# A GRU solved by sweeps: the share of the candidate formed from the complement of the update gate

## The edit

The sixteen-bit sweeps no longer form the update gate z. ScalarE's sigmoid of it, its third of the tile and its semaphore go. VectorE forms the share as (keep - 1) * candidate, that is, -z * candidate, by `scalar_tensor_tensor` in place of `tensor_tensor`, as the 32-bit sweeps do, and the scan subtracts the share in all sweeps. The reset gate and keep get tiles of their own.

```diff
-        g_rz16 = sb("g_rz16", [128, NCH, 3, CH], F16)
-        g_keep16 = g_rz16[:, :, 2, :]
+        g_r16 = sb("g_r16", [128, NCH, CH], F16)
+        g_keep16 = sb("g_keep16", [128, NCH, CH], F16)
...
                         act.wait_ge(g_z_pre, s + 1)
-                        if rough:
-                            act.activation(g_rz16[:, s, 1, :], g_pre(s, 1), ACT.Sigmoid).then_inc(g_z_ready, 1)
                         act.activation(keep[:, s, :], g_pre(s, 1), ACT.Sigmoid, scale=-1.0).then_inc(g_keep_ready, 1)
...
                         act.wait_ge(g_z_pre, s + 1)
-                        if k < rough:
-                            act.activation(g_rz16[:, j, 1, :], g_pre(j, 1), ACT.Sigmoid).then_inc(g_z_ready, 1)
                         act.activation(keep[:, j, :], g_pre(j, 1), ACT.Sigmoid, scale=-1.0).then_inc(g_keep_ready, 1)
...
-                    dve.tensor_tensor(g_rh16[k % 2][:, j, :], g_rz16[:, j, 0, :],
+                    dve.tensor_tensor(g_rh16[k % 2][:, j, :], g_r16[:, j, :],
                                       g_rough[(k - 1) % 3][:, j * CH:(j + 1) * CH], ALU.mult).then_inc(g_rh_ready, 1)
...
                     if k < rough:
-                        dve.wait_ge(g_z_ready, s + 1)
-                        dve.wait_ge(g_cand_ready, s + 1)
-                        dve.tensor_tensor(g_new16[:, j, :], g_rz16[:, j, 1, :], g_cand16[:, j, :],
-                                          ALU.mult).then_inc(g_new_ready, 1)
+                        keep, cand, new = g_keep16[:, j, :], g_cand16[:, j, :], g_new16[:, j, :]
                     else:
-
-                        kept(dve, s)
-                        dve.wait_ge(g_cand_ready, s + 1)
-                        dve.scalar_tensor_tensor(out=g_share(j), in0=g_keep[:, j, :], scalar=1.0, in1=g_share(j),
-                                                 op0=ALU.subtract, op1=ALU.mult).then_inc(g_new_ready, 1)
+                        keep, cand, new = g_keep[:, j, :], g_share(j), g_share(j)
+                    kept(dve, s)
+                    dve.wait_ge(g_cand_ready, s + 1)
+                    dve.scalar_tensor_tensor(out=new, in0=keep, scalar=1.0, in1=cand,
+                                             op0=ALU.subtract, op1=ALU.mult).then_inc(g_new_ready, 1)
...
                     dve.tensor_tensor_scan(h[:, j * CH + 1:(j + 1) * CH + 1], keep[:, j, :], new,
                                            h[:, j * CH:j * CH + 1] if j else 0.0, ALU.mult,
-                                           ALU.add if k < rough else ALU.subtract).then_inc(g_h_ready, 1)
+                                           ALU.subtract).then_inc(g_h_ready, 1)
```

More of the change, by code:

```diff
@@ L285, in recurrent_kernel @@
         g_r_pre, g_z_pre, g_keep_ready = sweep_sem("g_r_pre"), sweep_sem("g_z_pre"), sweep_sem("g_keep_ready")
-        g_r_ready, g_z_ready = sweep_sem("g_r_ready"), sweep_sem("g_z_ready")
+        g_r_ready = sweep_sem("g_r_ready")
         g_rh_ready, g_cand_pre, g_cand_ready = sweep_sem("g_rh_ready"), sweep_sem("g_cand_pre"), sweep_sem("g_cand_ready")
@@ L580, in gru @@
                         k, j = k0 + s // NCH, s % NCH
-                        reset, keep = (g_rz16[:, j, 0, :], g_keep16) if k < rough else (g_r[:, j, :], g_keep)
+                        reset, keep = (g_r16[:, j, :], g_keep16) if k < rough else (g_r[:, j, :], g_keep)
                         act.wait_ge(g_r_pre, nth(s, k0, 1))
```

## The program it belongs to

```python
def step(h, xs):
    xzt, xrt, xht = xs
    z = jax.nn.sigmoid(xzt + h @ U_z + vz)
    r = jax.nn.sigmoid(xrt + h @ U_r + vr)
    hh = jnp.tanh(xht + r * h @ U + vh)
    h_new = (1.0 - z) * h + z * hh
    return (h_new, h_new)
```

## Where the time went without the edit

| | before |
|---|---|
| median of 3 runs | 123.42 us (123.35 to 124.5) |
| the profiled execution | 123.66 us |
| its span on the slowest core | 121.9 us |
| spans of the 8 cores | 121.1 to 121.9 us |
| VectorE busy | 109.0 us (89%) |
| ScalarE busy | 98.2 us (81%) |
| TensorE matmul busy | 109.5 us (90%) |
| granted clock of TensorE, by core | 0.998 to 1.000 |

### Profiler output for the unedited kernel

The page is one execution under the profiler, slowest core; times in us unless marked ns, Lnnn a source line. Parts: engine busy times, 40 slices in busy tenths (PEclk is TensorE's granted clock), DMA queues, the critical chain, the costliest instruction groups (busy, mean ns, idle before and its releaser), DMA issues.

```text
span 121.9 us, 3685 instructions; the slowest of 8 cores (121.1 to 121.9 us)
## 1 busy us (share of the span) xinstructions
PE 109.5 (90%) x1145; PEld 86.7 (71%) x1145; DVE 109.0 (89%) x427; ACT 98.2 (81%) x436; POOL 33.5 (27%) x89
## 2 busy tenths in 40 slices
PE   5889999999899999999968887888999899999992
PEld 1279889799565567998555444546887799888881
DVE  2899999999999999994469998999999999999883
ACT  4197999989999999855559999999999898764620
POOL 7500200003465554453300000001554455432000
PEclk9999999999999999999999999999999999999999
DMA  2427333304232000000000000000000000000000
GB/s 32 168 85 254 88 96 87 82 11 100 80 89 86 1 5 3 3 5 0 0 0 0 0 5 0 5 0 0 5 0 0 3 5 0 0 0 0 11 0 24
DMA packets 4101, 4.07 MB, mean 33 GB/s; under 512 B 232, under 2 KB 3696, under 8 KB 4080
## 3 DMA queue, kind: packets, MB, share of 16 engines
q1 hardware_dynamic: 3936, 3.74, 10.4%
q10 hardware_dynamic: 144, 0.08, 0.6%
HBM read 3.76 MB, written 0.07 MB: 31 GB/s over the span
## 4 chain that ended last, share of the span: by engine, by line
PE 32%; ACT 30%; DVE 23%; issue 8%; DMA 4%; DVEq 1%
PE ps L1101 32%; ACT l_tc L520 5%; ACT l_ifo L534 4%; DVE g_h L941 4%; DVE g_rough L941 4%; DMA wx_x<-in_wx_x 4%; ACT l_ifo L533 3%; ACT l_ifo L530 3%; ACT ps L526 3%; DVE l_c L749 3%; ACT g_rz L583 2%; ACT g_rz L586 2%; DVE g_new L917 2%; ACT g_rz L587 2%; ACT g_cand L570 2%
## 5 line engine op out<-in xcount | busy, mean ns | idle before, releaser
L468 POOL TENSOR_TENSOR l_h<-l_ifo,l_tc 128x128 f32<-128x128 f32 x26 | 12.0, 462 | 25.6 <-ACT l_tc L520 25.6
L1101 PE MATMUL ps<-warm_rhs 128*128 128x256 bf16 (+2 forms) x83 | 16.0, 309 | 1.5 <-POOL warm_rhs L425 1.5
L520 ACT ACTIVATE l_tc<-l_c 128x128 f32<-128x128 f32 (+1 forms) x52 | 16.8, 323 | 0.5
L490 POOL TENSOR_TENSOR g_rh<-g_r,g_h 128x128 f32<-128x128 f32 x24 | 11.1, 463 | 12.3 <-ACT g_r L583 12.3
L1101 PE MATMUL ps<-g_rough,gu_lead 128*128 128x128 f16 x64 | 11.1, 223 | 3.2 <-DVE g_rough L941 0.8
L941 DVE TENSOR_TENSOR_SCAN g_rough<-g_rz,g_rough,g_new 128x128 f16<-128x128 f16 x24 | 11.9, 497 | 0.5 <-ACT g_rz L587 0.3
L530 ACT ACTIVATE l_ifo<-ps 128x384 f16<-128x384 f32 x24 | 11.5, 479 | 0.0
L534 ACT ACTIVATE l_ifo<-ps 128x256 f32<-128x256 f32 x28 | 11.3, 404 | 0.0
L1101 PE MATMUL ps<-g_rh,rest 128*128 128x128 f32 x56 | 11.2, 282 | 0.0
L1101 PEld LDWEIGHTS ps<-g_rough,gu_lead 128*128 128x128 f16 x64 | 5.4, 97 | 7.9 <-DVE g_rough L941 7.3
L1101 PE MATMUL ps<-l_rough,wh_lead 128*128 128x128 f16 x96 | 10.9, 221 | 0.1
(11 more groups left out here) (200 smaller groups left out, 374.4 us busy)
## 6 DMA issues: line engine op xcount, KB each, us to landing
w<-in_W SPq DMA_DIRECT2D x8, 256.0 KB
rest<-in_rest SPq DMA_DIRECT2D x1, 768.0 KB, 5.2
wx_x<-in_wx_x SPq DMA_DIRECT2D x1, 320.0 KB, 4.3
wh<-in_Wh SPq DMA_DIRECT2D x1, 256.0 KB, 2.6
wx_x<-in_wx_x SPq DMA_DIRECT2D x1, 192.0 KB, 4.3
small<-in_small ACTq DMA_DIRECT2D x1, 80.0 KB, 4.0
out<-sums SPq DMA_DIRECT2D x1, 64.0 KB, 1.6
b<-in_b SPq DMA_DIRECT2D x1, 4.0 KB
```

Source lines behind the costliest of these rows:

```text
L468: pool.tensor_tensor(l_h[:, j * CH + 1:(j + 1) * CH + 1], l_ifo[:, j, 2, :], l_tc[:, j, :], ALU.mult).then_inc(l_exact_h_ready, 1)
L490: pool.tensor_tensor(g_rh[k % 2][:, j, :], g_r[:, j, :], states[:, j * CH:(j + 1) * CH], ALU.mult).then_inc(g_exact_rh_ready, 1)
L520: act.activation(tc[:, i, :], l_c[:, i * CH:(i + 1) * CH], ACT.Tanh).then_inc(l_tc_ready, 1)
L1101: return pe.matmul(out_, lhsT, rhs, start=start, stop=True, skip_group_check=True)
```

## A guess before measuring

The prediction took ScalarE and VectorE to be both full in the sixteen-bit sweeps, with VectorE still needing its 0.69 us a step. A longer share, 2.4 us, less 0.8 us of waits, made 1.6 us net: 125.0 us, between 123.5 and 125.9.

## Timing with the edit

The edit cost 1.2% of the run time.

| | before | after |
|---|---|---|
| median of 4 runs | 123.39 us (123.35 to 124.5) | 125.18 us (124.8 to 125.68) |
| ratio, 95% interval | | 1.012 (1.0066 to 1.0175) |
| the profiled execution | 123.66 us | 125.22 us |
| its span on the slowest core | 121.9 us | 123.5 us |
| ScalarE busy | 98.2 us, 436 instructions | 95.0 us, 404 instructions |

The kernel is slower by 1.2% (1.5% by the medians alone). ScalarE lost 32 instructions, VectorE none.

A forecast was written before the change was run, and what follows sets the result against it.

The forecast's parts named there:

- The bound: Sixteen-bit sweeps, 28 steady steps: ScalarE (0.695 us a step) and VectorE (0.69) both full; ScalarE falling 0.17 us gains little.
- The longer share: VectorE's share in the sixteen-bit sweeps: 207 ns becomes about 292, adding some 85 ns to 28 steps, 2.4 us.
- The subtraction in the scan: VectorE's scan in the sixteen-bit sweeps: subtracting the share instead of adding it costs nothing.
- The case that the prediction held against itself: VectorE's share: the sixteen-bit scalar operation keeps 207 ns, only small waits on ScalarE go, ending at 122.7 us.
- The time given back: VectorE's small waits on ScalarE at the stretch's start and end and each sweep's first chunk: 0.8 us come back.

## Review

### Why the prediction was right, and which of its terms were off

The main cause: VectorE sets the pace of the sixteen-bit sweeps, and its share instruction became 60 ns longer (267 ns in place of 207). With that instruction changed alone, and ScalarE's fourth activation left in, the kernel took 124.95 us against 123.35 for the kernel before, timed beside it; with the activation removed alone (the share kept a product, of keep and candidate) it took 122.95 us, ratio 0.9976 (0.9941 to 1.001). The full change took 125.18 us. From the first to the last sixteen-bit scan the four kernels take 22.31 us (before), 23.85 (share alone), 21.90 (activation alone) and 23.81 (both), and on every core the same within 0.04 us.

- **The bound was named rightly.** The prediction said that ScalarE and VectorE were both full at 0.69 us a step, so that taking 0.17 us from ScalarE would gain little. Removing the activation alone shortened the stretch by 0.41 us in the trace, where 28 steps of 0.17 us would have been 4.8. The chain of waits of the kernel before ran through ScalarE for the first part of the stretch, and that did not make ScalarE the bound: VectorE was as full, and the chain shows one of two.
- **The longer share was put too high.** The prediction took the 292 ns of the 32-bit form and added 85 ns a step, over 28 steps: 2.4 us. The trace shows 60 (267 ns against 207). Over the stretch the effect is clean between the two kernels in which ScalarE is light: 23.81 less 21.90 is 1.91 us over 31 steps, 0.062 each. The subtraction in the scan cost nothing, as forecast (0.49 us a scan before and after). The case that the prediction held against itself, that the new form keeps the product's 207 ns, fell; by its own terms it should have stood at 122.6 us (123.42 less 0.8) and not at 122.7.
- **The time given back was put at twice its size.** The prediction's 0.8 us for VectorE's waits on ScalarE, an estimate for which it showed no row, is 0.41 us by the kernel with the activation alone removed: 0.05 at the first chunk of most sweeps, and most of one stall where a copy on ScalarE came between (0.88 us for that step before, 0.72 without the activation). At the start and the end of the stretch, where the prediction had also put such waits, nothing came back: the first step is 0.79 us with and without the activation, the last 0.89 with it and 0.93 without.
- **The two errors cancel, and that is luck.** The prediction's 2.4 less 0.8 is 1.6 us; 1.91 less 0.41 is 1.50 us, and the stretch grew by 1.50 us (22.31 to 23.81). The forecast of 125.0 us lies so close to 125.18 because both terms were too large. The median of the cores' spans grew by 1.6 us and the time by 1.8; what lies between 1.5 and 1.8 is within the spread of the runs, and no run shows where it arises.
- **What was given back has no use any more.** With the longer share, ScalarE's fourth activation costs next to nothing: the stretch is 23.85 us with it and 23.81 without, and the 0.04 us lie in the one step with the copy (0.80 against 0.76). In five steady microseconds ScalarE is busy for 4.07 us in place of 5.00, VectorE for all 5.00 in both. A stall of 0.31 to 0.34 us ahead of one scan stands in all four kernels. The profile puts it down to ScalarE in the two with the activation, but it is as long in the two without, so that it is not the activation's; no run shows its cause.
- **Why the share is longer.** Over 512 elements the sixteen-bit operation with a scalar took 691 ns, as did both 32-bit forms, and the sixteen-bit product 424 ns: from 128 to 512 elements the product grows by 200 ns where the 32-bit forms grow by 398, and the operation with a scalar has no such gain from sixteen bits. An estimate from this: over the 384 elements between, the product gains 198 ns on the 32-bit forms, which makes 66 for 128 elements, near the 60 of the sweeps. The Trainium skill, page "VectorE: DVE Perf Modes", section "The perf-mode tier table", puts `tensor_tensor` at twice the rate on bf16 tensors in SBUF as on fp32 ones. The growth of 200 against 398 ns agrees, here on f16. The same page of the Trainium skill, section "The TRN2 errata — SBUF-src ops pay a fixed extra latency per instruction", gives the 32-bit sum of two tensors as (N+151)/0.96 ns for N elements, and 691 ns at 512. The trace has 691 for the 32-bit product.

### What to carry to other kernels

When two engines are full at the same pace, relief for one is worth only the waits between them, and any nanosecond added to the other is paid in full at every step. So cost the replacement on the engine that takes the work: an algebraic saving of one activation became a loss because a sixteen-bit product of two tensors was replaced by an operation with a scalar that took as long as the 32-bit forms (691 ns over 512 elements). The chain of waits names one engine where two are full, and neither it nor busy time settles which one counts: with the share alone changed the chain ran through ScalarE for most of the stretch, and ScalarE was busy for all of five steady microseconds, yet taking its fourth activation out as well left the stretch at 23.81 us for 23.85. The distances between starts on each engine, and a run that relieves one of them alone, show it.

### What the runs showed of the hardware that was not expected

In the sweeps the sixteen-bit operation with a scalar takes 267 ns over 128 elements and the 32-bit one on PSUM 292, though both forms take 691 ns over 512 elements of SBUF. Set apart at the start of the kernel, the first operation with a scalar, a sixteen-bit one over 128 elements, took 403 to 417 ns on the eight cores, where the 32-bit one after it took 291 to 294; over 256 elements the sixteen-bit one took as long as the 32-bit one on six cores (424 to 426 ns) and 453 and 457 on two. No run here explains either.
